# Sums of squared head outputs as two one-pass products of a high and a low part

**Trace summary.** How to read it: one execution, slowest core, us unless ns; L and a number is a source line. 1 busy time by engine, 2 the same in 40 slices (tenths; PEclk the granted TensorE clock), 3 DMA queues, 4 the chain that set the end, 5 groups by cost and what they waited for, 6 DMA issues and landing times.

```text
span 111.8 us, 2326 instructions
## 1 busy us (share of the span) xinstructions
PE 104.7 (94%) x805; PEld 78.9 (71%) x805; DVE 75.0 (67%) x265; ACT 62.9 (56%) x125; POOL 40.4 (36%) x75
## 2 busy tenths in 40 slices
PE   6968999999999999999999999999999999999950
PEld 6846589586567677854567676666669999999940
DVE  2889819996494949462675775486398475756892
ACT  4754688872483786949671172323367656555450
POOL 6656000013040343233059946045035563030371
PEclk9999999999999999999999999999999999999997
DMA  2875610001210000000000000000000000302006
GB/s 60 245 181 189 177 42 0 6 12 35 52 36 12 3 6 0 0 0 0 6 0 3 0 0 0 9 0 0 0 0 0 0 6 0 94 0 75 19 3 185
DMA packets 7514, 4.07 MB, mean 36 GB/s; under 512 B 1840, under 2 KB 7056, under 8 KB 7504
## 3 DMA queue, kind: packets, MB, share of 16 engines
q1 hardware_dynamic: 6752, 3.73, 12.5%
q10 hardware_dynamic: 752, 0.21, 0.8%
HBM read 2.49 MB, written 1.05 MB: 32 GB/s over the span
## 4 chain that ended last, share of the span: by engine, by line
PE 84%; DVE 7%; POOL 4%; issue 2%; POOLq 1%; DVEq 0%
PE banks L563 10%; PE banks L603 10%; PE banks L537 9%; PE banks L544 9%; PE banks L390 5%; PE banks L468 4%; PE banks L445 4%; PE banks L406 4%; PE banks L498 3%; PE banks L589 3%; PE banks L591 3%; PE banks L416 3%; PE banks L486 3%; PE banks L379 2%; PE banks L476 2%; POOL x_rs L291 2%
## 5 line engine op out<-in xcount | busy, mean ns | idle before, releaser
L851 ACT ACTIVATE hid<-banks,b_col,alpha 128x512 f32<-128x512 f32 x16 | 12.2, 776 | 7.6 <-PE banks L591 7.6
L563 PEld LDWEIGHTS banks<-w_down,act_T 128*128 128x128 f32 (+1 forms) x96 | 12.5, 192 | 5.0 <-issue 4.4
L821 ACT ACTIVATE gate_s<-banks 128x512 f32<-128x512 f32 (+1 forms) x12 | 7.0, 594 | 15.7 <-PE banks L537 15.7
L1141 DVE TENSOR_TENSOR act_T<-banks,gate_s 128x512 f32<-128x512 f32 (+1 forms) x12 | 8.2, 687 | 10.7 <-PE banks L544 9.0
L299 POOL TENSOR_SCALAR_AFFINE_SELECT att<-att 128x256 f32<-128x256 f32 x16 | 5.9, 407 | 25.5 <-ACT att L778 25.5
L603 PEld LDWEIGHTS banks<-bin2T,hid 128*128 128x128 f32 x96 | 12.4, 191 | 0.9
L603 PE MATMUL banks<-bin2T,hid 128*128 128x128 f32 x96 | 12.7, 275 | 0.0
L563 PE MATMUL banks<-w_down,act_T 128*128 128x128 f32 (+1 forms) x96 | 12.5, 275 | 0.0
L537 PE MATMUL banks<-nT,w_gu 128*128 128x512 f32 (+1 forms) x24 | 12.3, 596 | 0.0
L544 PE MATMUL banks<-nT,w_gu 128*128 128x512 f32 (+1 forms) x24 | 12.3, 592 | 0.0
L352 POOL TENSOR_TENSOR ln_rs<-ln_ve,minus_half 128x1 f32<-128x1 f32 (+1 forms) x7 | 5.3, 754 | 11.9 <-DVE ln_ve L1194 11.8
(11 more groups left out here) (137 smaller groups left out, 227.7 us busy)
## 6 DMA issues: line engine op xcount, KB each, us to landing
xs<-_attn_hidden_states_dram SPq DMA_DIRECT2D x8, 128.0 KB, 3.3
out_dram<-xh SPq DMA_DIRECT2D x3, 256.0 KB, 2.3
w_in<-in_L_ffn_w_dram SPq DMA_DIRECT2D x2, 256.0 KB, 3.5
k_up<-qk SPq DMA_DIRECT2D x12, 32.0 KB, 2.0
out_dram<-xh SPq DMA_DIRECT2D x3, 64.0 KB, 1.8
gu_in<-in_L_attn_W_gate_dram SPq DMA_DIRECT2D x1, 176.0 KB, 3.1
gu_in<-in_L_attn_W_up_dram SPq DMA_DIRECT2D x1, 176.0 KB, 3.1
w_down<-in_L_attn_W_down_dram SPq DMA_DIRECT2D x2, 64.0 KB, 2.5
```

The lines of the kernel that those rows point to most:

```text
L563: ins = pe.matmul(down_ps[c % 2][:, cols(t)], act_T[0:IW[j], n % 3, cols(t)], w_down[0:IW[j], j, :], start=(j == 0 and t == 0), stop=(j == ...
L821: act.activation(gate_s[0:IW[j], n % 2, :], gate_ps[n % 2][0:IW[j], :], ACT.Silu)\
L851: act.activation(hid[:, n % 4, :], hid_ps[n % 3], ACT.Gelu, bias=b1_col[:, j:j + 1], scale=alpha1[:, j:j + 1]).then_inc(S["hid_ok"], 1)
L1141: dve.tensor_tensor(act_T[0:IW[j], n % 3, :], up_ps[n % 2][0:IW[j], :], gate_s[0:IW[j], n % 2, :], ALU.mult).then_inc(S["act_ok"], 1)
```

**Old kernel.**

| what | value |
| --- | --- |
| median of 3 runs | 113.92 us (113.91 to 114.74) |
| the profiled execution's own time | 113.87 us |
| its span in the profile | 111.8 us |
| PE (TensorE products) busy | 104.7 us, 94% |
| DVE (VectorE) busy | 75.0 us, 67% |
| ACT (ScalarE) busy | 62.9 us, 56% |
| POOL (GpSimd) busy | 40.4 us, 36% |
| chain that ended last, PE's share | 84% |
| chain that ended last, DVE's share | 7% |

**Reference program.**

```python
def _rms(x, w):
    return x * jax.lax.rsqrt(jnp.mean(x * x, axis=-1, keepdims=True) + EPS) * w
...
o = _gla_chunk(q, k, v, glog, NUM_HEADS)
g_out = (h @ Wg).reshape(o.shape)
o = _rms(o, gnorm_w) * (g_out * jax.nn.sigmoid(g_out))
attn_out = o.reshape(x.shape[0], x.shape[1], -1) @ Wo
x2 = attn_out + x
n = _rms(x2, mlp_norm_w)
mlp = jax.nn.silu(n @ W_gate) * (n @ W_up) @ W_down
return x2 + mlp
```

**Modification.** The squares `o_sq` are no longer an operand of the product. ScalarE copies them into `sq_hi`, a float32r tile, VectorE subtracts that from `o_sq` into `sq_lo`, and TensorE adds the products of both with `same_ones`, a float32r copy of `same_head`, in one PSUM bank. The subtraction stands behind the gating and ahead of the residual in VectorE's order. VectorE's half of the squares of x2 moves: in chunk c it works on those of chunk c - 2, ahead of `normed`, where it worked on those of c - 1 at the end; those of chunk 2 stay behind the loop.

```diff
+        same_ones = sb("same_ones", [P, P], F32R)
+        sq_hi = sb("sq_hi", [P, 2, CH], F32R)
+        sq_lo = sb("sq_lo", [P, 2, CH], F32R)
...
             def sum_squares(c):
-                pe.wait_ge(S["osq_ok"], c + 1)
-                if c == 0:
+
+                pe.wait_ge(S["sqhi_ok"], c + 1)
+                if c == 0:
+                    pe.wait_ge(S["ones_ok"], 1)
                     pe.wait_ge(S["qk_ok"], NC)
                 if c >= 1:
                     pe.wait_ge(S["oln_ok"], c)
-                pe.matmul(ssq_ps, same_head[:, :], o_sq[:, c % 2, :], start=True, stop=True).then_inc(S["ssq_pe"], 1)
+                pe.matmul(ssq_ps, same_ones[:, :], sq_hi[:, c % 2, :], start=True, stop=False)
+                pe.wait_ge(S["sqlo_ok"], c + 1)
+                pe.matmul(ssq_ps, same_ones[:, :], sq_lo[:, c % 2, :], start=False, stop=True).then_inc(S["ssq_pe"], 1)
...
             def square_o(c):
                 act.wait_ge(S["o_pe"], c + 1)
                 if c >= 2:
+                    act.wait_ge(S["sqlo_ok"], c - 1)
+                act.activation(o_sq[:, c % 2, :], o_ps, ACT.Square).then_inc(S["osq_ok"], 1)
+                act.wait_ge(S["osq_ok"], c + 1)
+                if c >= 2:
                     act.wait_ge(S["ssq_pe"], c - 1)
-                act.activation(o_sq[:, c % 2, :], o_ps, ACT.Square).then_inc(S["osq_ok"], 1)
+                act.activation(sq_hi[:, c % 2, :], o_sq[:, c % 2, :], ACT.Copy).then_inc(S["sqhi_ok"], 1)
...
+            def low_squares(c):
+                dve.wait_ge(S["sqhi_ok"], c + 1)
+                if c >= 2:
+                    dve.wait_ge(S["ssq_pe"], c - 1)
+                dve.tensor_tensor(sq_lo[:, c % 2, :], o_sq[:, c % 2, :], sq_hi[:, c % 2, :].bitcast(F32), ALU.subtract)\
+                    .then_inc(S["sqlo_ok"], 1)
...
             prepare_o()
+            dve.tensor_copy(same_ones[:, :], same_head[:, :]).then_inc(S["ones_ok"], 1)
             for c in range(NC):
                 mask(c, 0)
                 mask(c, 1)
                 make_state(c)
+                if c >= 2:
+                    squares_x2(c - 2)
                 if c >= 1:
                     normed(c - 1)
...
                 gated(c)
+                low_squares(c)
                 if c >= 1:
                     residual(c - 1)
-                    squares_x2(c - 1)
+            squares_x2(NC - 2)
             normed(NC - 1)
```

More of the change, by code:

```diff
@@ L192, in gla_block_and_binary_ffn @@
         S = {}
-        for name in ("eps_ok", "ident_ok", "consts_zero", "up_to_ok", "same_zero", "dsum_ok",
+        for name in ("eps_ok", "ident_ok", "consts_zero", "up_to_ok", "same_zero", "ones_ok", "dsum_ok",
                      "causal_ok", "att_zero", "keT_zero", "gk1T_ps", "gk1T_ok", "gkw_ps", "w_qk_ok", "w_v_ok", "w_z_ok",
@@ L199, in gla_block_and_binary_ffn @@
                      "v_ok", "v_act", "zb_ok", "zna_ok", "ze_ok", "zl_ok", "glog_ok", "dec_pe", "dec_ok", "qk_pe", "qk_ok", "k_ok",
-                     "kT_pe", "keT_ok", "s_pe", "attd_ok", "raw_ok", "attp_ok", "kv_pe", "carry_ok", "state_ok", "o_pe", "osq_ok", "ogs_ok", "ssq_pe",
+                     "kT_pe", "keT_ok", "s_pe", "attd_ok", "raw_ok", "attp_ok", "kv_pe", "carry_ok", "state_ok", "o_pe", "osq_ok", "sqhi_ok", "sqlo_ok", "ogs_ok", "ssq_pe",
                      "oln_ok", "ors_ok", "og_ok", "wo_pe", "x2_ok", "x2sqd_ok", "x2sqa_ok", "x2ln_ok", "x2ve_ok", "x2rs_ok", "x2rs3_ok", "n_ok",
```

**Outcome.** Change in run time: +0.5%.

The kernel after the change takes 114.54 us (median of 15 runs, 114.51 to 115.17), the kernel before 113.93 us beside it (15 runs). The ratio is 1.005, with a 95% interval of 1.0033 to 1.0067: 0.61 us slower. Every kernel here now and then has an execution that is some 0.6 us or more longer, so times are medians, and the traces are of the usual executions, but for that of the kernel with only the copy of the ones moved (115.15 us). The profiled execution of the kernel after took 114.51 us, with a span of 112.6 us.

What follows compares the result with a forecast made beforehand. The prediction took TensorE to bound the kernel (84% of the chain), but to wait for ScalarE and VectorE where the change acts. Terms 0.2 + 0.1 + 0.75, less a little slack, gave about +0.9: 114.8 us, range 114.2 to 115.6.

Steps and rivals of the forecast that it cites:

- TensorE's saved time mostly does not count: Each chunk's sum of squares: some 0.5 us less TensorE work mostly only widens its wait for the masked scores.
- the half microsecond a chunk: TensorE's sum of squares: a float32 product of 1.02 us becomes two one-pass products of about 0.22 each.
- The last chunk pays in full, 0.75 us: Last chunk: the subtraction between gating and residual moves the residual from 48.40 to near 49.15; root, multiplication and TensorE follow.
- The first chunk pays 0.2, by ScalarE's copy in front of the scores' copy: First chunk: ScalarE's copy of about 0.6 us pushes the next scores' copy, started at 31.48, by an estimated 0.2 us.
- The second and third chunk lose 0.1, by the moved squares of x2: Second and third chunks: ScalarE's copy hides; VectorE's later squares push the multiplication by the root by about 0.1.
- The sum, 0.9: Whole kernel: 0.2 + 0.1 + 0.75, less a little slack, about +0.9 us.
- the slack: In the sum over the chunks: a little, unsized, taken off the added terms to reach about +0.9.

**Why the prediction was right.**

The prediction said 114.8 us, 0.9 slower, within 114.2 to 115.6; the kernel takes 114.54, beside 113.93 for the kernel before, 0.61 slower. Its direction and main cause hold; that its sum comes near is in part luck, as the points say.

The main cause of the slowdown is VectorE's subtraction that makes the low part in the last chunk. It stands ahead of the residual of the third chunk, which does not need it, and puts it back by 0.65 us. Two paths from the residual to the last projection are late with it: the squares of x2, the root of the last head outputs and VectorE's multiplication by it, and TensorE's own transposition, which needs that residual, with the three products behind it. With the last chunk alone back in float32 the last projection came 0.70 us earlier, and the kernel took 114.08 us, beside 113.90 for the kernel before.

Point by point:

- *TensorE's saved time mostly does not count* (said: it only widens the wait for the masked scores). Right. Of the half microsecond a chunk that was forecast, 0.40 showed in the third chunk (the forecast set a record's length of 1.02 us, which is modelled, against distances between starts of 0.22; by distances the float32 product takes 0.86). The products behind the last outputs were 0.27 us late all the same, since the outputs waited for GpSimd's half of the mask. With one one-pass product and no added work, TensorE was 2.1 us less busy and the last projection started 0.05 us earlier than before the change; in the last chunk what ended TensorE's wait there was not a mask but the residual.
- *The last chunk pays in full, 0.75 us.* Right in its cause; the size is 0.65. The subtraction lasted 0.69 us, but the next instruction on VectorE started 0.61 after it (48.65 and 49.26), and about 0.05 went into the wait for ScalarE's copy. One step of the path is not as told: the prediction had TensorE with nothing else to do but wait for the multiplication. By the traces TensorE ended its own products within 0.02 us of the multiplication, before the change (52.41 and 52.39) and after it (53.25 and 53.26), and was late by the same residual.
- *The first chunk pays 0.2, by ScalarE's copy in front of the scores' copy.* This step failed, and the number came out near by luck: the scores' copy of the second chunk was 0.17 us late. ScalarE's copy cost only 0.04: with the last chunk in float32 and the copy of the ones moved, the scores' copy started at 31.52 us, at 31.48 before the change. The loss of the first chunk was the float32r copy of the ones ahead of the first mask, which the prediction had not priced: 0.21 us long, it put the mask, the state and the first outputs back by 0.15. Moving that copy into a pause of VectorE gave 114.39 us, 0.49 above the kernel before in place of 0.61.
- *The second and third chunk lose 0.1, by the moved squares of x2.* The size holds, the reason does not. With the last chunk in float32 and the copy of the ones moved, the last chunk's squares were still 0.07 us late, but the moved squares are not the cause: put back, they left the time at 114.50 us. By the trace the loss arises in the second chunk, where the first chunk's subtraction and low product put back the root, the multiplication by it and the projection; no run changed that alone.
- *The sum, 0.9.* Its terms add up to 1.05, and the slack that was taken off had no row behind it. In the traces the last projection moved by 0.88 us and the issue of the last store by 0.88 (109.76 to 110.64). The time moved by 0.61. The difference lies outside the chain that the prediction summed, and is open.

One choice was not tried: the subtraction behind the residual. The residual would start earlier, but in TensorE's order the low product stands ahead of the transposition, so the cost may only move.

**What to carry to other kernels.**

A saving on the busiest engine is worth what the wait behind it allows: look at what that engine does next, and whether it starts then or still waits for another engine. Work that is added to an engine whose instructions run in order is paid by all that stands behind it, needed or not; look where it stands in the last round of a loop, where no later round covers it, and put one-time preparations into a pause that the timeline shows. Look for a second path of the same length before you call one the only one: here the chain showed one of two that ended within 0.02 us. Where an instruction waits for two engines, the one that the profile names can be the wrong one: here VectorE's mask was named, and put 0.53 us later it left the start of the outputs where it was (39.11 and 39.12).

**What the runs showed that was not expected.**

Part of the time lies outside the traced instructions, and it differs from kernel to kernel. The measured time less the start of the last store's issue, counted from the start of the span, is 4.11 us in the kernel before, 4.12 with the last chunk in float32 and 4.12 with that and the copy of the ones moved, but 3.87 after the change, 3.88 with the squares put back, 3.90 with only the copy of the ones moved, and 3.73 with one one-pass product (for example 113.87 - 109.76, and 114.51 - 110.64). It is no chance of one execution: the time exceeds the span by 2.06 to 2.18 us in all runs of the kernel before, and by 1.83 to 1.92 after the change. The first instructions and the last store look alike in all of them. So the kernels whose last chunk sums in float32 stand at 4.1, and those without at 3.7 to 3.9, but no run here shows why, nor whether it lies ahead of the first instruction or behind the last; it hides about a quarter of a microsecond of what the split costs in the trace.

VectorE's successive instructions of 128x512 overlap a little: the residual started 0.61 us behind a subtraction of 0.69.
